# First batch of a fused adaLN block: who scales the feature tiles, who takes their rests, and the order of the first rotations

## The diff under test

In the first batch ScalarE scales the odd feature tiles and VectorE the even ones; VectorE takes the rests of all tiles and Pool of none. ScalarE rounds the key weights (`split_qk(0, 2)`, `split_qk(0, 3)`) before the features instead of between the halves, and Pool takes their rests at once. The first two rotations follow one another on Pool ahead of the rests of the value weights, and ScalarE's list is put in a like order, with the third rotation's rounding ahead of `mod_out(7)`. The order of TensorE and of the DMA issues is the same.

```diff
-                        if kt % 2:
-                            pe.wait_ge(ln_lo, KT // 2 * c + kt // 2 + 1)
-                        else:
-                            pe.wait_ge(ln_lo_even, KT // 2 * c + kt // 2 + 1)
+                        pe.wait_ge(first_lo, KT * c + kt + 1)
...
# ScalarE
+            def ln_mod(c, kt):
+
+                if kt == 1:
+                    act.wait_ge(mcol, 1)
+                    for half in range(2):
+                        act.wait_ge(ln_tt[half], 4 * (c + 1))
+                part = xT[:, kt, c * BANK:(c + 1) * BANK]
+                act.activation(part, part, ACT.Identity, bias=shift_a[:, B * kt:B * kt + 1],
+                               scale=scale_a[:, B * kt:B * kt + 1]).then_inc(h_odd, 1)
+
             def ln_round(c, kt):
-                act.wait_ge(h_ok, KT * c + kt + 1)
+                act.wait_ge(h_odd if kt % 2 else h_even, KT // 2 * c + kt // 2 + 1)
...
-            for kt in range(KT):
-                ln_round(0, kt)
             for n in range(2, 4):
                 split_qk(0, n)
-            mod_out(4)
-            for kt in range(KT):
-                ln_round(1, kt)
-            mod_out(5)
+            for c in range(2):
+                for kt in range(0, KT, 2):
+                    ln_mod(c, kt + 1)
+                    ln_round(c, kt)
+                    ln_round(c, kt + 1)
+                if c == 0:
+                    mod_out(4)
+            round_rot(0, 0)
             for half in range(2):
                 split_v(0, half)
-            round_rot(0, 0)
+            mod_out(5)
             round_rot(0, 1)
-            mod_out(6)
             for n in range(2):
                 split_qk(1, n)
+            mod_out(6)
+            round_rot(0, 2)
             mod_out(7)
-            round_rot(0, 2)
             round_rot(0, 3)
...
# VectorE
-            for c in range(2):
-                for kt in range(KT):
-                    ln_mod(c, kt)
-                    if kt % 2:
-                        ln_rest(c, kt - 1)
-                    if (c, kt) == (1, 4):
-                        rope_products(0, 0)
+            pairs = [(c, kt) for c in range(2) for kt in range(0, KT, 2)]
+            ln_mod(*pairs[0])
+            for j, (c, kt) in enumerate(pairs):
+                if j + 1 < len(pairs):
+                    ln_mod(*pairs[j + 1])
+                ln_rest(c, kt)
+                ln_rest(c, kt + 1)
+                if (c, kt) == (1, 2):
+                    rope_products(0, 0)
...
# Pool
-            for n in range(2):
-                rest_qk(0, n)
-            for kt in range(1, KT, 2):
-                ln_rest(0, kt)
-            for n in range(2, 4):
-                rest_qk(0, n)
-            for kt in range(1, KT, 2):
-                ln_rest(1, kt)
-                if kt == 3:
-                    rope_total(0, 0)
+            for n in range(4):
+                rest_qk(0, n)
+            for n in range(2):
+                rope_total(0, n)
+                rest_rot(0, n)
             for half in range(2):
                 rest_v(0, half)
-            rest_rot(0, 0)
-            rope_total(0, 1)
-            rest_rot(0, 1)
             for n in range(2):
                 rest_qk(1, n)
```

More of the change, by code:

```diff
@@ L401, in adaln_block @@
         ln_hi = sem("ln_hi")
-        h_ok = sem("h_ok")
+        h_even = sem("h_even")
+        h_odd = sem("h_odd")
+        first_lo = sem("first_lo")
         ln_lo = sem("ln_lo")
-        ln_lo_even = sem("ln_lo_even")
         h_cp = [sem("h_cp0"), sem("h_cp1")]
@@ L986, in store_next @@
             def store_next(tt, half):
-                sp.wait_ge(ln_lo, NT + 2 * tt + half + 1)
+                sp.wait_ge(ln_lo, 2 * tt + half + 1)
                 for a, part in enumerate((h_next_hi, h_next)):
@@ L1730, in ln_mod @@
                 dve.tensor_scalar(part, part, scale_a[:, B * kt:B * kt + 1], shift_a[:, B * kt:B * kt + 1], ALU.mult,
-                                  ALU.add).then_inc(h_ok, 1)
+                                  ALU.add).then_inc(h_even, 1)
             def ln_rest(c, kt):
@@ L1736, in ln_rest @@
                 dve.tensor_tensor(hT_lo[:, kt, cols], xT[:, kt, cols], hT_hi[:, kt, cols].bitcast(F32),
-                                  ALU.subtract).then_inc(ln_lo_even, 1)
+                                  ALU.subtract).then_inc(first_lo, 1)
             def next_mod(tt, half):
@@ L1896, in ln_rstd @@
                 pool.tensor_tensor(rstd[:, tt % 2:tt % 2 + 1], vareps[:, :], minus_half[:, :], ALU.pow).then_inc(ln_rs, 1)
[L1898 to L1902, removed]
             def next_rest(tt, half):
```

## The computation

```python
# x: (2, 1024, 1024) float32; 32 heads of 32; D = 1024
mod = (silu(c) @ wmod).reshape(2, 6, 1, D)             # six vectors for each batch
sa, ca, ga, sb, cb, gb = (mod[:, i] for i in range(6))  # ga, gb: magnitude held at >= 0.25
h = layernorm(x) * (1 + ca) + sa                        # the features
q, k, v = h @ wq, h @ wk, h @ wv
q, k = rotary(q), rotary(k)
x = x + ga * (softmax(causal(q @ k.T * 32 ** -0.5)) @ v) @ wo
h = layernorm(x) * (1 + cb) + sb
x = x + gb * (base_linear(h) + gated_low_rank_experts(h))
```

## Baseline

| what | value |
|---|---|
| time, median of 3 runs (lowest to highest) | 1658.51 us (1657.69 to 1659.34) |
| the profiled execution: time, span of the core | 1659.32 us, 1657.4 us |
| busy: PE, DVE, ACT, POOL | 96%, 58%, 62%, 37% |
| mean granted TensorE clock, whole span | 0.98 |
| granted clock from 50 to 52 us, from 98 to 101 us | 0.50, 0.50 |
| `mod_chunk` of 16 matmuls at 86.73 us (clock 1.00) | 1.92 us |

### Its profile

How to read it: one execution, slowest core, us unless ns; L and a number is a source line. 1 busy time by engine, 2 the same in 40 slices (tenths; PEclk the granted TensorE clock), 3 DMA queues, 4 the chain that set the end, 5 groups by cost and what they waited for, 6 DMA issues and landing times.

```text
span 1657.4 us, 29434 instructions
## 1 busy us (share of the span) xinstructions
PE 1584.3 (96%) x9530; PEld 1179.2 (71%) x9530; DVE 965.7 (58%) x2932; ACT 1030.0 (62%) x2662; POOL 615.6 (37%) x485
## 2 busy tenths in 40 slices
PE   4899999999999999999999999998989999999996
PEld 3556767667677767777777777775668888888885
DVE  5627577676765746666657566665654545454533
ACT  2347888989889878898898898988520101010100
POOL 3633253443533424234234243237014343433332
PEclk9999999999999999999999999997989999999998
DMA  9673444445443383243323332354431111111110
GB/s 349 225 257 83 110 101 115 117 111 138 126 113 77 88 274 93 60 102 73 83 73 86 97 75 61 91 168 112 101 103 51 63 54 60 64 52 66 48 63 26
DMA packets 172034, 174.43 MB, mean 105 GB/s; under 512 B 21044, under 2 KB 120676, under 8 KB 171896
## 3 DMA queue, kind: packets, MB, share of 16 engines
q1 hardware_dynamic: 169784, 168.54, 36.4%
q10 hardware_dynamic: 2112, 4.19, 0.8%
HBM read 96.65 MB, written 25.18 MB: 74 GB/s over the span
## 4 chain that ended last, share of the span: by engine, by line
PE 70%; DVE 8%; DMA 6%; POOL 6%; issue 6%; ACT 4%; SPq 1%; DVEq 0%; ACTq 0%; POOLq 0%
PE ps_s L1254 14%; PE ps_qkv L1254 13%; PE ps_s L1296 9%; PE ps_pv L1323 9%; PE ps_t L1265 8%; PE ps_s L701 5%; PE ps_qkv L673 3%; PE ps_s L673 3%; DMA x<-in_L_attn_x_dram 2%; POOL h_lo L904 1%; DMA x_start<-in_L_attn_x_dram 1%; DMA out_dram<-x 1%; POOL x L919 1%; DVE rows_sb L1776 1%; POOL xn L917 1%
## 5 line engine op out<-in xcount | busy, mean ns | idle before, releaser
L1516 ACT ACTIVATE rows_sb<-rows_sb,bias_m 128x640 f32<-128x640 f32 (+7 forms) x512 | 396.1, 774 | 12.5
L1776 DVE CUSTOM_DVE_ANT_0 rows_sb<-ps_t,mask 128x512 f32<-128x512 f32 (+3 forms) x512 | 296.8, 586 | 166.8 <-PE ps_t L1265 158.3
L1552 ACT ACTIVATE probsT<-ps_s 128x512 f32<-128x512 f32 (+2 forms) x640 | 321.2, 542 | 41.3 <-PE ps_s L1296 23.5
L1265 PE MATMUL ps_t<-stk 96*128 96x512 f32 (+3 forms) x768 | 269.8, 354 | 9.4 <-DVE smax L1776 7.3
L1296 PE MATMUL ps_s<-stk 98*128 98x512 f32 (+3 forms) x768 | 228.1, 378 | 1.9 <-ACT probsT L1552 1.2
L1802 DVE TENSOR_TENSOR ps_s<-ps_s,mask_t 128x128 f32<-128x128 f32 (+1 forms) x384 | 120.4, 340 | 170.9 <-PE ps_s L1296 167.2
L1296 PEld LDWEIGHTS ps_s<-stk 98*128 98x128 f32 x768 | 128.9, 191 | 84.9 <-issue 52.4
L1265 PEld LDWEIGHTS ps_t<-stk 96*128 96x128 f32 x768 | 147.1, 192 | 58.4 <-DVE smax L1776 12.4
L1937 POOL TENSOR_TENSOR rope_b<-rope_b,rope_sin 128x512 f32<-128x512 f32 x64 | 82.7, 1293 | 281.8 <-DVE rope_b L1761 281.8
L1323 PE MATMUL ps_pv<-probsT,v_all 128*32 128x256 f32 (+1 forms) x2816 | 181.8, 352 | 0.0
L1254 PE MATMUL ps_qkv<-hT_hi,w_hi 128*128 128x512 f32 x384 | 158.9, 414 | 7.9 <-DVE hT_lo L1736 4.0
(11 more groups left out here) (213 smaller groups left out, 3049.9 us busy)
## 6 DMA issues: line engine op xcount, KB each, us to landing
stk<-rot SPq DMA_DIRECT2D x384, 128.0 KB, 2.4
probsT<-in_L_wmod_dram SPq DMA_DIRECT2D x5, 2048.0 KB, 10.6
wm_one<-in_L_wmod_dram SPq DMA_DIRECT2D x5, 2048.0 KB, 14.3
w_raw<-in_L_attn_wq_dram SPq DMA_DIRECT2D x16, 512.0 KB, 4.1
w_raw<-in_L_attn_wk_dram SPq DMA_DIRECT2D x16, 512.0 KB, 4.8
w_raw<-in_L_attn_wv_dram SPq DMA_DIRECT2D x16, 512.0 KB, 4.1
attn_scratch<-attn_sb SPq DMA_DIRECT2D x128, 64.0 KB, 2.8
h_scratch<-h_pair SPq DMA_DIRECT2D x32, 256.0 KB, 2.9
```

What stands on the lines that cost most here:

```text
L1265: pe.matmul(bank[:, 0:c1 - c0], stk[0:3 * HD, u % 2, 0, qt // 4, h, qt % 4 * P:(qt % 4 + 1) * P], stk[0:3 * HD, u % 2, 1, part, h, 0:c1 - ...
L1516: act.activation(row, row, ACT.Exp, bias=bias_m[:, qt, h:h + 1], scale=SCALE, accum_out=sums[:, qt // 4, h, qt % 4:qt % 4 + 1]).then_inc(s ...
L1552: act.activation(probsT[:, w % 4, hs[0]:hs[-1] + 1, 0:n], s_bank[(NS * u + k) % 3][:, 0:len(hs) * n].rearrange("p (h n) -> p h n", h=len(hs)),
L1776: dve.tensor_tensor_reduce(rows_sb[:, to, at + c0:at + c1], bank[:, 0:n], mask[:, BANK - n:BANK] if last else mask[:, 0:1].broadcast_to([P ...
```

## A guess before measuring

TensorE was taken to bound the kernel (96% busy), but not where the change acts. Gains of 1.5 + 1.5 + 1.5 + 3.1 + 1.7 + 1.0 = 10.3 us, less 1 us for new collisions, gave 1649.3 us, range 1646 to 1655.5.

## Timing with the edit

Change in run time: -0.39%.

| | before | after |
|---|---|---|
| median of 6 runs each, run side by side (lowest to highest) | 1659.09 us (1657.69 to 1659.96) | 1651.66 us (1650.57 to 1656.21) |
| ratio, 95% interval | | 0.9961 (0.9948 to 0.9974) |
| the profiled execution: time, span | 1659.32 us, 1657.4 us | 1654.51 us, 1652.7 us |

The kernel became 7.4 us faster by the medians. The forecast was 9.2 us (1649.3 us), with 1646 to 1655.5 as its range.

What follows compares the result with a forecast made beforehand.

Steps and rivals of the forecast that it cites:

- The new order of the rotations: First rotation no longer behind Pool's other rests: fourth projection's 1.5 us wait goes; second rotation ends near 75, not 85 us.
- the load of product 8: Modulation load behind the stacking, issued near 79.5, not 89.08 us: saves 3.1 us waiting, 1.7 and 1.0 us half clock.
- The pace of the tiles: Feature tiles on VectorE and ScalarE: a pair takes near 1.9 us instead of about 2.8 us.
- The first projection: On TensorE: starts about 1.5 us later for Pool's early key-weight rests, but net ends 1.5 us earlier.
- The third projection's stalls: TensorE's stalls in the third projection go, for a gain of 1.5 us.
- the fourth's wait: The fourth projection's wait of 1.5 us goes, as the first rotation no longer stands behind Pool's other rests.
- the term behind it: Later stages, TensorE's own, should keep nearly all of the 10.3 us; 1 us taken off for what collides anew.
- The case on the other side: First projection delayed some 3 us, loads still limit first score rows: all given back, about 1661 us; no separate chance given.

## Looking back

### Why the prediction was right, and where a term was off

Times said to be counted from the mark begin at the last sums of the prologue on TensorE, those of product 3 of `wmod` (products are numbered from 0), since the prologue itself varies. The lead is by how much earlier than in the kernel before a product starts, counted so.

**The main cause.** The kernel is 7.4 us faster (ratio 0.9961, 0.9948 to 0.9974) because ScalarE scales the odd tiles and VectorE takes all rests, so that Pool does no work on the tiles. With this part alone, and every rotation and weight split in the old order, the kernel took 1652.11 us beside 1658.38 us (ratio 0.9958, 0.9945 to 0.9970): all of the gain, as far as these intervals tell. A pair of tiles takes 1.66 us on VectorE instead of 2.8, no projection of the changed kernel waits for a tile once it has begun (0.2 us with the tiles alone), and since Pool is free and the features end sooner, the stacking behind the second rotation is issued 6.8 us earlier with the tiles alone, and with it the load behind it. ScalarE's scalings and VectorE's rests were not tried apart.

**The new order of the rotations adds nothing on top that can be told.** It was forecast as the step that removes a wait of 1.5 us ahead of the fourth projection and helps to bring the load of product 8 forward. Alone it is worth 2.1 us (1656.27 us, ratio 0.9982, 0.9971 to 0.9993), but together with the tiles it is not seen: the wait of 1.5 us goes with the tiles alone too, and of the 8.2 us by which the stacking is issued earlier in the changed kernel, 1.5 us come from the new order together with the early split. With the new order and the tiles, but the key-weight split late as before, the kernel took 1651.99 us (ratio 0.9948, 0.9934 to 0.9961); it differs from the one with the tiles alone (0.9958) in the order only. The intervals overlap, and the one profile of each has the new order 2.0 us ahead by product 11 (68.3 against 70.3 us), so that a gain of up to some 2 us is open. The prediction put the parts into one sum and didn't ask which of them would have done the same work alone.

**The pace of the tiles** was forecast at 1.9 us a pair and measured at 1.66 us on VectorE and 1.75 us on ScalarE, whose scaling took 0.81 us and not the 0.6 that the forecast gave it. The first projection was to start 1.5 us later and end 1.5 us earlier; counted from the mark it starts 1.2 us later and ends 2.2 us earlier. The reason for the late start held: with the key-weight split put back behind the first tiles, VectorE's first two scalings took 1.00 us instead of 2.54 us, and TensorE's wait was 2.58 us instead of 3.79. In that kernel Pool stood idle at the time (its rests ran from 46.5 to 49.1 us and the scalings began at 49.52), and ScalarE was at work on the same tiles as before, so the slow scalings go with Pool and not with ScalarE. The Trainium skill (SBUF — State Buffer, "Who interferes with whom") says that the two engines share one pair of ports and that a scaling in a two-port mode is shut out for the whole of Pool's instruction; the trace agrees, with 0.5 us for a scaling beside an idle Pool and 2.54 us for two while Pool's row of 5.23 us runs.

**The third projection's stalls and the fourth's wait** were forecast at 1.5 us each. Over the third projection, from product 5 to product 6, the lead grew by 1.38 us (from 2.30 to 3.68), and over the fourth, to product 7, by 1.53 us (to 5.21).

**The load of product 8** was forecast at 5.8 us, for the wait of 3.1 us ahead of it and the half clock behind that. From the start of product 7 to the sums of product 8 the lead grew by 5.36 us (from 5.21 to 10.57). The whole sum stood at 10.3 us in the prediction and at 10.57 us in the trace at this point, where two small misses offset each other: the projections gave 5.2 us and not 4.5, the load 5.4 and not 5.8. The times on the way there were too early as well: the load was to be issued 9.6 us earlier and to land 3 us ahead of TensorE. It was issued 6.0 us earlier, or 8.2 us counted from the mark, took 8.3 us and landed just as TensorE came to it (91.4 us). The wait went with nothing in hand, and the loads behind it had none either.

**What was mis-sized is the term behind it.** The prediction said that later stages would keep nearly all of it, and took off 1 us. In the trace 4.1 us are gone by product 11 (10.57 down to 6.44). The four last loads, one load of weights and two stackings fill the DMA engines for 28.9 us at 344 GB/s, before and after. The burst as a whole came 8.2 us earlier, but the load of product 10, issued behind the second stacking, only 6.2 us, and it took 9.9 us to land instead of 10.6. TensorE came 9.9 us earlier and had about 1 us in hand before, so it now waits 0.44 us ahead of product 9 and 1.92 us ahead of product 10. By the start of product 10 the lead is down to 7.97 us; the rest, 1.5 us, goes in the half clock behind that wait, 1.1 us of it in the 16 matmuls (3.01 us against 1.92).

**Exchanging the loads removes one wait and makes another.** Three exchanges were tried. In the kernel before, the load of product 8 ahead of the stacking gave 2.4 us (ratio 0.9984, 0.9975 to 0.9993) of the 5.8 us that the wait and its half clock cost. In the changed kernel the same exchange gave nothing that can be told (1651.18 us, ratio 0.9954, 0.9935 to 0.9972): the first score row waits 1.40 us for the stacking that now queues behind the load. With the load of product 10 ahead of the second stacking (1649.94 us, ratio 0.9937, 0.9924 to 0.9951) the wait moved from product 10 to product 11, where it is 1.76 us; its interval just overlaps the changed kernel's, so that a gain of some microseconds stays open there. In the profiles each exchange removed its own wait and another one took its place. That the DMA engines' throughput is the limit behind them all would fit the DMA share of 1.03 over those 28.9 us in the changed kernel, but that was only argued: no kernel with less to move was run.

The case on the other side, in which a late first projection and the loads give all of it back (about 1661 us), did not come about: the first projection started late, by 1.2 us and not 3, and the loads did become the limit of the score rows again, but only after 10.6 us had been gained.

What stays open: why half clock follows one wait and not another like it. In 16 matmuls it cost 1.7 us at product 8 before and 1.1 us at product 10 after, so that differences of 1 to 2 us between single profiles can come from it alone. The changed kernel also escapes a stretch at half clock that the kernel before has near 128 us, which is how the lead of 6.4 us at product 11 becomes 6.9 us at the end; whether that is the change's doing isn't shown.

### What to carry to other kernels

When a change takes work off an engine that feeds many stages, ask first what the freed engine does by itself for the later ones; here it brought the rotations forward by 6.8 us with no new order. A gain upstream of a burst of loads was kept only as far as the burst moved too: compare the lead of the computing engine (9.9 us here) with how much earlier its next loads land (6.9 us for product 10), add what the engine had in hand before (1.0 us), and take the smaller of the two. And lay two profiles over each other from a mark just ahead of the change, for a prologue that varies by 2 us hides a third of an effect of 7 us.

### What the runs showed of the hardware that was not expected

- Of waits alike in length some had half clock behind them and some had none. A wait of 1.92 us ahead of product 10 of `wmod` in the changed kernel was followed by 16 matmuls in 3.01 us; waits of 2.21 and 2.07 us in the kernel with only the tiles moved to other engines, and of 2.05 us in the changed kernel with the key-weight split put back behind the first tiles, were followed by 16 such matmuls in 1.92 and 1.93 us.
- VectorE's subtractions, too, are slow beside Pool. Two take 1.28 us beside an idle Pool; four took 5.79 us beside the first rotation's sums (from 67.17 us on in the changed kernel). The Trainium skill (SBUF — State Buffer, "Who interferes with whom") has this for VectorE instructions with two inputs in SBUF beside a Pool instruction that reads SBUF, which these are.
- The prologue's third product of `wmod` took 1.92 us in three of the profiles and 2.67 to 3.64 us in the other five, with the same TensorE instructions ahead of it. The start of the last sums of the prologue moved by up to 3.6 us (43.50 to 47.06 us): 1.7 us of the largest difference lie in this product, and 1.5 us lie ahead of it.
